# The last layer norm and the output stores, moved into the last block of the feed-forward stage

**Trace summary.** How to read it: one execution, slowest core, us unless ns; L and a number is a source line. 1 busy time by engine, 2 the same in 40 slices (tenths; PEclk the granted TensorE clock), 3 DMA queues, 4 the chain that set the end, 5 groups by cost and what they waited for, 6 DMA issues and landing times. The chain is left out here.

```text
span 3944.4 us, 53071 instructions
## 1 busy us (share of the span) xinstructions
PE 3485.5 (88%) x18713; PEld 2422.7 (61%) x18714; DVE 1760.1 (45%) x5074; ACT 1233.8 (31%) x2714; POOL 287.2 (7%) x317
## 2 busy tenths in 40 slices
PE   7899999989999999977947898988888865999996
PEld 7666777756777777753424555544444434777774
DVE  4433444435444444431154545555555546334445
ACT  1222333323333333332112333334434434122111
POOL 2222000011000000023130000000000000000000
PEclk8999999999999999978967998999988877999998
DMA  6511111122111111123440000000000001000001
GB/s 238 187 38 38 53 48 48 45 94 86 46 45 43 45 45 45 32 111 135 133 133 1 2 2 2 18 10 18 4 5 7 1 25 41 11 21 11 11 21 43
DMA packets 83092, 191.62 MB, mean 49 GB/s; under 512 B 23424, under 2 KB 27520, under 8 KB 81864
## 3 DMA queue, kind: packets, MB, share of 16 engines
q0 software_dynamic: 32912, 100.03, 8.2%
q1 hardware_dynamic: 50048, 89.82, 6.6%
HBM read 138.30 MB, written 50.47 MB: 48 GB/s over the span
## 5 line engine op out<-in xcount | busy, mean ns | idle before, releaser
L1762 DVE TENSOR_REDUCE mx_n<-bank 128x6 f32<-128x768 f32 (+1 forms) x256 | 279.8, 1093 | 234.9 <-PE bank L1542 142.6
L1673 ACT ACTIVATE probsT_n<-bank 128x768 f32<-128x768 f32 (+1 forms) x256 | 235.9, 921 | 352.5 <-PE bank L1561 196.2
L1536 PE MATMUL bank<-kT_n,qT_n 48*128 48x256 f32 (+1 forms) x1024 | 143.4, 362 | 133.7 <-DVE mx_n L1762 131.5
L447 PE MATMUL bank<-wo_s,work_s 128*128 128x512 f32 x512 | 229.0, 598 | 6.3 <-ACT work_s L479 3.8
L447 PE MATMUL bank<-wo_x,work_x 128*128 128x512 f32 x512 | 227.2, 594 | 5.0 <-ACT work_x L479 3.8
L1536 PEld LDWEIGHTS bank<-kT_n,qT_n 48*128 48x128 f32 x1024 | 89.7, 213 | 211.8 <-DVE mx_n L1762 138.9
L479 ACT ACTIVATE work_s<-bank 128x512 f32<-128x512 f32 (+1 forms) x224 | 104.2, 465 | 353.9 <-PE bank L436 174.1
L479 ACT ACTIVATE work_x<-bank 128x256 f32<-128x256 f32 (+1 forms) x240 | 109.6, 460 | 322.6 <-PE bank L436 188.4
L584 DVE CUSTOM_DVE_ANT_0 work_x<-bank,work_x 128x256 f32<-128x256 f32 x256 | 97.8, 419 | 220.7 <-issue 220.7
L525 ACT ACTIVATE work_x<-work_x 128x256 f32<-128x256 f32 x256 | 128.3, 502 | 196.0 <-DVE work_x L589 196.0
L584 DVE CUSTOM_DVE_ANT_0 work_s<-bank,const 128x128 f32<-128x128 f32 (+1 forms) x256 | 80.8, 353 | 214.7 <-issue 214.7
(11 more groups left out here) (375 smaller groups left out, 7100.1 us busy)
## 6 DMA issues: line engine op xcount, KB each, us to landing
wq_lo_s<-wq_lo_s POOLq DMA_DIRECT2D x64, 512.0 KB, 3.6
wq_lo_x<-wq_lo_x POOLq DMA_DIRECT2D x64, 512.0 KB, 3.5
expert_rows<-table_zero SPq DMA_DIRECT2D x20, 512.0 KB, 14.2
work_m<-expert_rows SPq DMA_DIRECT2D x40, 256.0 KB, 2.6
expert_products<-work_m POOLq DMA_DIRECT2D x40, 256.0 KB, 2.7
expert_table<-table_zero SPq DMA_DIRECT2D x16, 512.0 KB, 14.1
weights_m<-expert_table SPq DMA_DIRECT2D x4, 2048.0 KB, 9.6
ug_rows<-in_L_ffn_W_gate SPq DMA_DIRECT2D x9, 512.0 KB, 3.6
```

The costliest lines, as they stand in the source:

```text
L447: last = pe.matmul(out[t][:, :], oT[:, h, t * P:(t + 1) * P], wo[:, h, :], start=(h == 0), stop=(h == H - 1), skip_group_check=True)
L1536: last = pe.matmul(out, q, kT[half(h, ROWS), n % 2, key_block(n, h), 0:keys], start=(t == 0), stop=cross(n), skip_group_check=True)
L1673: act.activation(probsT[:, turn_ % SLOT_PAIRS, :, 0:cols], scoreT[:, :, 0:cols], ACT.Exp, scale=SCALE)\
L1762: dve.tensor_reduce(to.rearrange("p t h -> p h t"), seen, AX.X, ALU.max).then_inc(s["scores_read"], 1)
```

**Timings so far.**

| | us |
|---|---|
| median of 3 runs | 3955.1 |
| profiled execution, its own time | 3946.09 |
| its span | 3944.4 |
| TensorE busy in the span | 3485.5 (88%) |
| VectorE busy in the span | 1760.1 (45%) |
| 3710.00 to 3868.00: TensorE busy, VectorE busy, of 158.00 | 154.41, 65.45 |
| 3868.00 to 3886.00: the same, of 18.00 | 17.33, 6.42 |
| 3886.00 to 3909.40: the same, of 23.40 | 21.97, 8.99 |
| 3909.40 to 3944.40: the same, of 35.00 | 0.00, 26.15 |

**Task.**

```python
def _layernorm(x, axis=-1, eps=1e-05):
    m = jnp.mean(x, axis=axis, keepdims=True)
    v = jnp.var(x, axis=axis, keepdims=True)
    return (x - m) / jnp.sqrt(v + eps)
...
def _L1_ffn_ref(input, ...):              # INTER = 2048, HIDDEN = 512
    x = fwht(x * SU_ug) / SCALE
    x_up = x @ W_up.T * (Wscale_ug[:INTER] * SCALE)
    x_gate = x @ W_gate.T * (Wscale_ug[INTER:] * SCALE)
    x = jax.nn.silu(x_gate) * x_up
    x = fwht(x * SU_dp) / SCALE
    x = x @ W_down.T * (Wscale_dp * SCALE)
...
x = _layernorm(x + _L1_ffn_ref(x, ...), axis=-1)
return x
```

**Modification.**

`last_norm` and its block are gone; its buffers and two semaphores move into `hadamard_ffn`. In the last block VectorE norms a group right after the group's last sum, and SyncE stores it. Groups 0 to 2 are normed whole, group 3 in two halves, each behind its two sums. For that the last pair of blocks stands on VectorE behind the loop as code of its own; the other engines keep their loops.

```diff
+        NORM_TILES = [(g * GT, (g + 1) * GT) for g in range(NGROUP - 1)] + [(ND - GT, ND - GT // 2), (ND - GT // 2, ND)]
...
+            out = out_dram.rearrange("b (t p) d -> p (b t) d", p=P)
+            for i, (lo, hi) in enumerate(NORM_TILES):
+                sp.wait_ge(s["normed"], i + 1)
+                sp.dma_start(out[:, lo:hi, :], chip.x[:, lo:hi, :]).then_inc(s["out_stored"], 16)
             sp.wait_ge(s["rows_loaded"], 32 * (NBLOCK + 1))
+            sp.wait_ge(s["out_stored"], 16 * len(NORM_TILES))
...
-            def add_down(blk, g):
-                for t in range(GT):
+            def add_down(blk, g, tiles=range(GT)):
+                for t in tiles:
...
+            def norm_tiles(lo, hi):
+
+                n = hi - lo
+                dve.drain()
+                for i in range(n):
+                    dve.bn_stats(stat[:, i, :], chip.x[:, lo + i, :])
+                dve.drain()
+                for i in range(n):
+                    dve.bn_aggr(agg[:, i, :], stat[:, i, :])
+                dve.drain()
+                rsqrt(dve, rstd[:, 0:n], agg[:, 0:n, 1], var[:, 0:n], newton[:, 0:n])
+                for i in range(n):
+                    last = dve.tensor_scalar(chip.x[:, lo + i, :], chip.x[:, lo + i, :], agg[:, i, 0:1], rstd[:, i:i + 1],
+                                             ALU.subtract, ALU.mult)
+                last.then_inc(s["normed"], 1)
...
-            def pair_of_blocks(i, upper):
+            def pair_of_blocks(i, upper, last=False):
...
                         if g >= 1:
                             add_down(blk, g - 1)
-                    add_down(blk, NGROUP - 1)
+                            if last and par == 1:
+                                norm_tiles(*NORM_TILES[g - 1])
+                    if last and par == 1:
+                        for i in range(2):
+                            add_down(blk, NGROUP - 1, range(i * GT // 2, (i + 1) * GT // 2))
+                            norm_tiles(*NORM_TILES[NGROUP - 1 + i])
+                    else:
+                        add_down(blk, NGROUP - 1)
...
-                with dve.Fori(NBLOCK // 4 * upper, NBLOCK // 4 * (1 + upper)) as i:
+                with dve.Fori(NBLOCK // 4 * upper, NBLOCK // 4 * (1 + upper) - upper) as i:
                     pair_of_blocks(i, upper)
...
+            pair_of_blocks(NBLOCK // 2 - 1, True, last=True)
...
-        last_norm(nc, chip, out)
```

More of the change, by code:

```diff
@@ L2020, in hadamard_ffn @@
 def hadamard_ffn(nc, chip, sign_up_dram, sign_down_dram, scale_up_dram, scale_down_dram,
-                 up_dram, gate_dram, down_dram):
+                 up_dram, gate_dram, down_dram, out_dram):
     with ExitStack() as c:
@@ L2036, in hadamard_ffn @@
         h_hi, h_lo = (sb(n, [P, 2, BLOCK, GROUP], FP32R) for n in ("h_hi", "h_lo"))
+        stat, agg = sb("last_stat", [P, GT, 6]), sb("last_agg", [P, GT, 2])
+        var, rstd, newton = sb("last_var", [P, GT]), sb("last_rstd", [P, GT]), sb("last_newton", [P, GT])
         s = {n: c.enter_context(nc.semaphore(f"{n}_f")) for n in (
@@ L2039, in hadamard_ffn @@
             "gate_ready", "up_ready", "silu_ready", "h_ready", "h_hi_ready", "h_lo_ready", "d_hi_ready",
-            "d_lo_ready", "down_ready", "added")}
+            "d_lo_ready", "down_ready", "added", "normed", "out_stored")}
         turn, gate, up, dbank = chip.bank[0:2], chip.bank[2:4], chip.bank[4:6], chip.bank[6:8]
@@ L2269, in decoder @@
                              (x1_wq, x1_wkv[:, 0:DIM], x1_wkv[:, DIM:], x1_wout), ctx_1024, x1_bout)
-        hadamard_ffn(nc, chip, su_ug, su_dp, ws_ug, ws_dp, w_up, w_gate, w_down)
-        last_norm(nc, chip, out)
+        hadamard_ffn(nc, chip, su_ug, su_dp, ws_ug, ws_dp, w_up, w_gate, w_down, out)
 _INS = ['x', 'ctx_1024', 'fside_BxSx2_0', 'mask_BxS2_bf1', 'const', 'L0_attn_Wq', 'L0_attn_Wk', 'L0_attn_Wv', 'L0_attn_Wo',
```

**Outcome.** The edit hardly moved the run time (-0.37%).

The changed kernel took 3935.31 us (median of 12 runs, 3924.24 to 3946.03), the kernel before 3950.87 us in the same comparison (12 runs, 3939.1 to 3961.7). The ratio is 0.9963, 95% interval 0.9948 to 0.9978: 14.6 us less, between 8.7 and 20.5. The two medians lie 15.6 apart.

What follows compares the result with a forecast made beforehand. TensorE paces the last block, then VectorE alone bounds the end: VectorE ending 15.3 us earlier plus perhaps 0.4 from the smaller last store gives about 15.7 us less. Predicted 3939.5 us, between 3927 and 3949.

Steps and rivals of the forecast that it cites:

- Two norms hidden, TensorE not held back: Last feed-forward block, groups 0 and 1: norms run under the next groups' work; VectorE's second multiply just on time, near 3878.7.
- The third norm, group 2's, not hidden, and TensorE stopped by it: Behind group 2's last sum: norm open from 3903.70 to near 3911.3; TensorE stops after two tiles of group 3.
- VectorE's end: End of the last block: third norm, then 13.0 us of sums and half norms; VectorE ends near 3924.3, 15.3 earlier.
- The half norm: Group 3's norm of two tiles: half the statistics and scaling saved, chain of small instructions stays; 5.2 us each.
- The last store: Store behind VectorE's end: half as large, perhaps 0.4 us less.
- The level and the chances: Whole kernel: 3939.5 us; chance of faster by over 0.5% 0.28, within 0.5% 0.69, slower by over 0.5% 0.03.
- the gain forecast: Whole kernel: VectorE's earlier end and the smaller last store together save about 15.7 us, 0.4%.
- the likeliest case: Whole kernel: time within 0.5% of the kernel before, chance 0.69.
- The feared case: Last block: three norms hold back split and multiplies, TensorE waits out each; 7 us more, about 3962; no own chance given.

**Why the prediction was right, and which term was off.**

The main cause of the measured gain: two of the four norms, those of groups 0 and 1 of the last block, now run on VectorE while TensorE works on the next groups, and cost nothing there. With the same code but all four norms behind the last sum, the kernel took 3954.51 us against 3951.05 us of before (ratio 1.0014, 1.0000 to 1.0028), and the stretch from the end of group 2's last sum to the end of the span took 41.17 us. With only those two norms taken under TensorE's work it took 25.57, 15.60 less; with the whole change 24.05. The kernel before took 40.70.

- **Two norms hidden, TensorE not held back: right.** In each group VectorE multiplies twice to make h. The prediction had the first multiply late behind the norm and the second just on time. The trace has the first 2.9 us later than before and the second at the same distance from the sum ahead of the norm (11.43 against 11.42 us). The groups take 17.48 and 17.96 us with the norms in them and took 17.52 and 18.00 without. The slack left is thin: VectorE waited 0.44 us there.
- **The third norm, group 2's, not hidden, and TensorE stopped by it: right.** TensorE idled for 6.31 us while VectorE normed group 2. With that norm left out the stretch to the end of the span was 6.11 us shorter, 17.94 in place of 24.05. Nothing was lost by the stop: in the change VectorE waited for nobody behind that sum. And nothing was won by the early place: with the norm put behind TensorE's last products and group 3 normed whole, VectorE ended 20.74 us after group 2's last sum, and in the change 20.83. With group 3 whole in both orders the late place ended 0.32 sooner (20.74 against 21.06). The late order has VectorE wait for TensorE between the sums (5.44 us for four sums of 0.69), the change has no waits and a second chain of small instructions.
- **VectorE's end: right.** The sum of one norm, four sums and two half norms was to end 20.6 us after group 2's last sum; it was 20.83. The half norm was set at 5.2 us, though the halves that the prediction names give 7.55 - (2.47 + 1.91) / 2 = 5.36; it took 5.3 us (3908.99 to 3914.29) where a whole one takes 7.56: the statistics and the scaling halve, the chain of small instructions does not. The Trainium skill, page "VectorE: DVE Perf Modes", section "The TRN2 errata — SBUF-src ops pay a fixed extra latency per instruction", says that VectorE's instructions with sources in SBUF run slower by a fixed cost each, not by a factor. The trace agrees as far as it goes: the small instructions took 0.16 to 0.17 us with two elements a partition as with four.
- **The last store: the term that was mis-sized.** The prediction took "perhaps 0.4 less" for half the bytes; that was a guess, as its row of stores holds one size only. The transfer took 2.8 us where a whole group takes 4.3 to 4.4, and the span ended 3.22 us behind VectorE in place of 4.75: 1.5 less. That, less 0.2 on VectorE, is why the change took 16.65 us out of the trace where 15.7 were forecast. The Trainium skill, page "DMA: Bandwidth & Descriptors", section "Anatomy of one DMA — SWDGE (gpsimd) path", splits a transfer into a fixed part of about 2.0 us and bytes / 436e9; by its second part 512 KB less would be 1.2 us less, an estimate for GpSimd's transfers. The stores here go out by SyncE, and the measurement, 1.5, decides. Half the bytes took well over half of the time, which fits a fixed part and a part by bytes; two sizes can't show more.
- **What the halving of group 3 is worth.** It pays by the store, not on VectorE. With group 3 normed whole the stretch took 25.90 us; VectorE ended only 0.23 later (21.06 against 20.83), since the second chain of small instructions that the halves cost took the place of two waits (2.42 and 0.77 us). VectorE waited there for TensorE's products, which ran at a granted clock of 0.50 for 2.70 us behind TensorE's stop.
- **The level and the chances.** The predicted 3939.5 us stood on a median of 3955.1 for the kernel before; in the comparison that median was 3950.87, and the changed kernel took 3935.31: the 4.2 us between forecast and measurement are the base, 4.2 too high. That the gain forecast, 15.7, lies so close to the medians' 15.6 is partly luck: the interval of the runs, 8.7 to 20.5, can't tell it from the trace's 16.65. A gain of 0.37% (0.22% to 0.52%) is the likeliest case as forecast, within 0.5%. The feared case, TensorE waiting out every norm (about 3962 us), did not come.

**What to carry to other kernels.**

A serial last step on an engine that is half idle in the stage before is worth moving into that stage as far as a finished part exists early enough; read from the timeline of one group whether the engine's next urgent instruction still comes on time, and do not use the engine's share of the whole span. What can't be hidden any more is the work behind the last finished part: three orders of that work ended VectorE within 0.32 us of each other here: the norm of group 2 last and group 3 whole 20.74 us behind the same sum, the norm of group 2 early and group 3 in halves 20.83, that norm early and group 3 whole 21.06. The size of the last transfer made more of a difference, 1.6 us. So try a small last store, and see whether the extra instructions that it costs fall into waits. One split, into halves, was measured here; finer ones were not.

**What was not expected.**

- **TensorE's clock behind the stop.** In the changed kernel the granted clock was 1.00 until TensorE stopped. Behind the idle time of 6.31 us the products ran at 0.50, the lower level of 1.2 GHz, to their end, 5.50 us; a pair of matmuls took 1.05 us in place of 0.62. With group 3 normed whole the stop was as long, but behind 2.70 us of products at 0.50 the clock was back up (0.92 over the next 1.70). Why the one took longer than the other was not tried. Rows by stretch: the stretch, its us, busy time and count for TensorE, its weight loads, VectorE, ScalarE and GpSimd, granted clock of TensorE, DMA share, GB/s. The changed kernel comes first, the one with group 3 normed whole second.

```profile
3900.05:3901.90 1.85, 1.85 (x9) 1.31 (x7) 1.76 (x3) 0.00 (x0) 0.00 (x0) 1.00 0.00 0
3901.90:3908.35 6.45, 0.14 (x1) 0.00 (x1) 5.46 (x23) 0.00 (x0) 0.00 (x0) 0.92 0.00 0
3908.35:3913.85 5.50, 5.49 (x12) 3.79 (x12) 4.43 (x18) 0.00 (x0) 0.00 (x0) 0.50 0.53 194
```

```profile
3915.10:3921.40 6.30, 0.00 (x1) 0.00 (x1) 5.31 (x22) 0.00 (x0) 0.00 (x0) 0.69 0.00 0
3921.40:3924.10 2.70, 2.70 (x6) 2.17 (x7) 0.54 (x1) 0.00 (x0) 0.00 (x0) 0.50 0.92 344
3924.10:3925.80 1.70, 1.69 (x7) 1.07 (x5) 0.69 (x1) 0.00 (x0) 0.00 (x0) 0.92 0.20 71
```

In the changed kernel this cost nothing: the slow products ended at 3913.83, and VectorE came for the first of the last two at 3914.21 and for the second at 3914.80.

- **Where runs differ.** In six traces the input products of the feed-forward stage start between 3262.3 and 3278.8 us, 16.5 apart, though all six kernels have the same code up to there; from their last start to group 2's last sum all take 583.7 to 584.9 us. So in these traces the spread that hides a change at the end of the program comes from the stages ahead of it; what makes it there was not tried.
